# Other merge lists for two interleaved streams of a fused four-layer network

## The diff under test

The five lists of `ORDER` are replaced by others. They come from a further search that takes the mean of each segment's measured durations, where the lists before took the median. The number of segments of each engine and stream, each stream's own order on each engine, and all instructions, waits and addresses stay. The first line of each list shows how the lists differ (the rest of each is replaced in the same way):

```diff
     pe=(2498, int(""
-        "444822181410880258c01020810000335b7b7fb76bb60450b74eddace45a55a981c92142240a7cdd464838a13656dea0b3e9"
+        "82098021069a828004621690000000009f1bbbeb75fb308215f4edd5ca252d7ab0325209244067d54f9103921da7959485de"
...
     act=(1741, int(""
-        "888040194410648209080404e67ff6f67bbef2ab0492a31941100e002110a576bda6f5c23a11356d5141fab51ffffa80826a"
+        "4410040760c3008aa20800001b33fddf66fbed511aa16a246c1101a002085b56db526f766a1084dd19c28f9b62fffee40426"
...
     dve=(2030, int(""
-        "10019c448c84102064c044501430ad2f6ecce5e711071e9739cba21341769d70d150b9b21d1c1e314e2edafd8332312308e7"
+        "80564488caa40d01143182040087296e7659be718066e8f3ac4a52b40f59d6950d0ba99f0291e319cee31bf8c3a80384997e"
...
     pool=(610, int(""
-        "84c56482d685653532821a33934b77e63fb25c04a2531b1afc0ff65229612d4362fbbb1f8db49519a8887db362b52a42162b"
+        "2004c2f24c154962b529821327c3697bed1fb55408a4524eb2fc0ff55249519643657bb71fb34c8d51a920b79763352a821a"
...
     sp=(26, int(""
-        "e0e573", 16)))
+        "396d95", 16)))
```

More of the change, by code:

```diff
@@ L83 @@
-        "85a5b1dde9ffdee5f1e3dad7eff38b448248a058fa73ca13121c38edb4839f4ffffffd67ef77ddffbfff2a38d2db79531010"
-        "15fd17f99eaa89608ea7dff", 16)),
-    act=(1741, int(""
-        "888040194410648209080404e67ff6f67bbef2ab0492a31941100e002110a576bda6f5c23a11356d5141fab51ffffa80826a"
[L87 to L90, removed]
@@ L91 @@
-    dve=(2030, int(""
-        "10019c448c84102064c044501430ad2f6ecce5e711071e9739cba21341769d70d150b9b21d1c1e314e2edafd8332312308e7"
[L93 to L97, removed]
+        "82098021069a828004621690000000009f1bbbeb75fb308215f4edd5ca252d7ab0325209244067d54f9103921da7959485de"
@@ new lines @@
+        "b736a0942d75d4a0100c5f67bde6dff4bec0800125395a462e424050906575fcf03880041a0f46cb3fadfd7dcf0f86d1ef7f"
+        "ee672e70af66fddffbe3839181550147bbdaa2688183c5b454885debd9d324a86aed501000c5ed7b79bbf72dfc142070ee65"
+        "ba28649dfffe1c41520264804a41003302d9f9bb6fabafbfce3c63e7fe6df4eddacb494abab02d181488405f68e56902c48b"
+        "0cf6d4a2ffb6f58dfaaea85a9d64054038bf55795ecac142150c8ed4b4884353c6bffce42c81d1010000002abf1f7faeb75f"
+        "485a671ddd5ffdee6f2d959b7f7fb8d8501512050f377ca251112837df48293ff7ffffed7def7ddffff7f3238d2daf552004"
@@ new lines @@
+        "42bf61ff99d3a82644eeb5ff", 16)),
+    act=(1741, int(""
+        "4410040760c3008aa20800001b33fddf66fbed511aa16a246c1101a002085b56db526f766a1084dd19c28f9b62fffee40426"
+        "b95aa4b21022b0a780e0024eb0d4fddf79fffbfebc9c2a747f7fdc30e80c118210848ecced443f6e5c0a294dc5418fb371bf"
+        "f7a62ac77ccf12452af9c09af0004080916ab93f7bfdebfffefbdad2ec10aa28cc220160020824c7db753fdcd35732c2dace"
+        "2c3c7d2c5fa452c70b7cd20869c4eb8f6a00040001f39e7bbecffefbffc5d8e19a7fbd0f01104a011025146fbf02cfffffef"
+        "f79fde7ff1f1874bef4905b9437ee049d7f", 16)),
@@ new lines @@
+    dve=(2030, int(""
+        "80564488caa40d01143182040087296e7659be718066e8f3ac4a52b40f59d6950d0ba99f0291e319cee31bf8c3a80384997e"
+        "0b37f36ce7ddd9f0ccc547428ce84265021091110506eaf0a00c56fe71f4a1fefaa55af4c5f3afff4f03cfc9ab345e59f345"
+        "50c18d0ee506fe2b3123011d86e2cd7edb2de6dddef6f598e98c623c918a526485284600400085cddb6b7fcf592ffe4e6e8f"
+        "3ac7c04b40f3f2695150dc389e2a171453bc9d6fcf90ade31e44cbafe1e33b46d94f37c63991d4c1a41a35d4b22451400001"
+        "680136dd9b94d3c8f3717ff3cf951eb77f97547595468d66af340ac3091cfd915bffffdf37f9cffefbff1e31c71a77f000da"
+        "cf9fd", 16)),
@@ L98 @@
     pool=(610, int(""
-        "84c56482d685653532821a33934b77e63fb25c04a2531b1afc0ff65229612d4362fbbb1f8db49519a8887db362b52a42162b"
-        "936abfef29e2d841784938a97a33fa9512c28e49fffeb67fd1d", 16)),
+        "2004c2f24c154962b529821327c3697bed1fb55408a4524eb2fc0ff55249519643657bb71fb34c8d51a920b79763352a821a"
+        "27935b77ef29ea64233908d4aa7633fb4512924ca9fffe73f7d1d", 16)),
     sp=(26, int(""
-        "e0e573", 16)))
+        "396d95", 16)))
 def weave(program, order):
```

## The program it belongs to

```python
x = x + L0_xattn(ctx, norm(x))   # 16 heads of 64, keys: context and latents
x = x + L0_attn(norm(x))         # gated linear recurrence
x = x + L0_ffn(norm(x))          # linear layer with routed low-rank experts
x = x + L1_xattn(norm(x), ctx)
x = x + L1_attn(norm(x))         # linear attention, 16 heads of 8
x = x + L1_ffn(norm(x))          # causal attention with rotary positions, then 4 experts, top 2
x = x + L2_xattn(ctx, norm(x))   # 8 heads of 64, keys: context and latents
x = x + L2_attn(norm(x))         # windowed attention
x = x + L2_ffn(norm(x))          # 8 experts, top 1, with capacity
x = x + L3_xattn(norm(x), ctx)
x = x + L3_attn(norm(x))         # convolution, state space scan, gate
x = x + L3_ffn(norm(x))          # 8 experts, top 1
```

## Baseline

| | before |
| --- | --- |
| median of 3 runs | 2424.98 us (2421.55 to 2429.14) |
| time of the profiled execution | 2427.39 us |
| its span | 2425.6 us |
| TensorE matmul (PE), busy | 2312.0 us, 95% |
| TensorE weight load (PEld), busy | 1567.8 us, 65% |
| VectorE (DVE), busy | 1490.3 us, 61% |
| ScalarE (ACT), busy | 1163.5 us, 48% |
| GpSimd (POOL), busy | 916.8 us, 38% |
| mean granted TensorE clock | 0.991 |
| chain that ended last | PE 75%, DVE 16%, issue 3%, ACT 3%, POOL 3% |

### Profiler output for the unedited kernel

One profiled execution on the slowest core, in us unless ns is written; L12 is line 12 of the kernel. 1 busy time (PEld: TensorE's weight loads), 2 busy tenths in 40 slices (PEclk: granted clock), 3 DMA queues, 4 the chain that ended last, 5 costly groups with the idle time before them and its releaser, 6 DMA issues.

```text
span 2425.6 us, 41921 instructions
## 1 busy us (share of the span) xinstructions
PE 2312.0 (95%) x16426; PEld 1567.8 (65%) x16426; DVE 1490.3 (61%) x4040; ACT 1163.5 (48%) x2998; POOL 916.8 (38%) x853
## 2 busy tenths in 40 slices
PE   9999989999989999999999999999999999999998
PEld 6766656666766665666666675666666666666665
DVE  6457566666575567666564567756665555665653
ACT  5544334555445533445644453545555445354543
POOL 5334353433234336434332444543323243544310
PEclk9999999999999999999999999999999999999999
DMA  5000000000000000000000000000000000000000
GB/s 235 1 1 1 1 14 1 10 1 27 1 1 1 1 1 10 18 10 1 19 1 1 1 1 5 10 14 10 10 5 1 1 1 1 1 1 1 2 1 14
DMA packets 6821, 26.57 MB, mean 11 GB/s; under 512 B 864, under 2 KB 992, under 8 KB 5984
## 3 DMA queue, kind: packets, MB, share of 16 engines
q1 hardware_dynamic: 6624, 23.89, 2.7%
HBM read 21.79 MB, written 2.10 MB: 10 GB/s over the span
## 4 chain that ended last, share of the span: by engine, by line
PE 75%; DVE 16%; issue 3%; ACT 3%; POOL 3%; DMA 0%; POOLq 0%; DVEq 0%; SPq 0%
PE ps L486 9%; PE ps L499 8%; PE ps L549 7%; PE ps L518 6%; PE ps L510 4%; PE ps L889 4%; PE ps L628 4%; PE ps L603 3%; PE ps L471 3%; PE ps L596 3%; PE ps L650 3%; PE ps L601 3%; PE ps L677 2%; PE ps L846 2%; DVE P L1405 2%
## 5 line engine op out<-in xcount | busy, mean ns | idle before, releaser
L1919 POOL TENSOR_TENSOR P<-P,small 128x384 f32<-128x384 f32 x384 | 316.1, 845 | 564.0 <-DVE small L1430 564.0
L1140 ACT ACTIVATE P<-ps,small 128x192 f32<-128x192 f32 x768 | 315.0, 425 | 134.3 <-DVE small L1422 132.8
L1892 POOL TENSOR_TENSOR small<-small,mhalf 128x4 f32<-128x4 f32 x112 | 126.5, 1130 | 511.9 <-DVE small L1410 255.2
L499 PE MATMUL ps<-kvT,big 128*128 128x192 f32 x1536 | 311.4, 333 | 4.5 <-DVE big L1439 1.8
L499 PEld LDWEIGHTS ps<-kvT,big 128*128 128x128 f32 x1536 | 248.8, 190 | 74.9 <-issue 45.1
L1422 DVE TENSOR_REDUCE small<-ps 128x2 f32<-128x384 f32 x384 | 208.3, 550 | 108.8 <-PE ps L499 100.4
L486 PEld LDWEIGHTS ps<-wts,P 128*128 128x128 f32 x1920 | 232.3, 192 | 45.3 <-issue 30.6
L486 PE MATMUL ps<-wts,P 128*128 128x128 f32 x1920 | 247.8, 278 | 3.8 <-DVE P L1827 2.1
L2009 POOL TENSOR_TENSOR P<-T 128x512 f32<-128x512 f32 x96 | 125.4, 1306 | 197.2 <-DVE T L1709 128.2
L518 PEld LDWEIGHTS ps<-value,big 128*128 128x128 f32 x1536 | 178.6, 192 | 28.3 <-issue 18.6
L518 PE MATMUL ps<-value,big 128*128 128x128 f32 x1536 | 188.0, 278 | 0.1
(11 more groups left out here) (287 smaller groups left out, 4495.6 us busy)
## 6 DMA issues: line engine op xcount, KB each, us to landing
ctok<-ctok_dram SPq DMA_DIRECT2D x8, 512.0 KB, 4.1
ctxT<-ctx_dram SPq DMA_DIRECT2D x8, 512.0 KB, 4.1
wts<-weights_dram SPq DMA_DIRECT2D x1, 2530.0 KB, 23.3
wts<-weights_dram SPq DMA_DIRECT2D x1, 2189.0 KB, 17.8
X<-x_dram SPq DMA_DIRECT2D x8, 256.0 KB, 3.5
big<-fold_dram SPq DMA_DIRECT2D x2, 1024.0 KB, 8.5
out_dram<-X SPq DMA_DIRECT2D x8, 256.0 KB, 2.3
wts<-weights_dram SPq DMA_DIRECT2D x1, 1536.0 KB, 25.8
```

Source lines behind the costliest of these rows:

```text
L499: m = pe.matmul(ps[s][:, at:at + KEYS], big[s][:, BANK * b + 128 * p:BANK * b + 128 * p + 128], kvT[s][:, keys_at(b):keys_at(b) + KEYS], s ...
L1140: m = act.activation(probs(s, b // 2)[:, to:to + KEYS], ps[s][:, at:at + KEYS], ACT.Exp, bias=small[s][:, 4 * e + p:4 * e + p + 1], accum_ ...
L1892: pool.tensor_tensor(rstd(s, name, n), variance(s, name, n), mhalf[:, 0:n], ALU.pow).then_inc(*sig("rstd", s))
L1919: m = pool.tensor_tensor(view, view, over(small[s][:, at:at + 2], 2, [128, 2, KEYS]), ALU.mult)
```

## Timing with the edit

Run time stayed within half a per cent, down by 0.28%.

| | before | after |
| --- | --- | --- |
| median of 20 runs | 2424.64 us (2418.77 to 2429.72) | 2418.38 us (2412.43 to 2420.76) |
| ratio | | 0.9972, 95% interval 0.9965 to 0.9979 |
| time of the profiled execution, span | 2427.39, 2425.6 us | 2419.10, 2417.3 us |
| TensorE matmul, busy | 2312.0 us | 2312.5 us |
| TensorE idle (span less busy) | 113.6 us | 104.8 us |

The kernel is faster by 6.3 us, 0.28%. TensorE's busy time is the same within 0.5 us, and the clock of the two profiled executions too, so the 8.3 us between the spans are TensorE's idle time, 8.8 us less.

The account below looks back on a forecast made before the run. TensorE was taken to bound the kernel nearly everywhere, busy 2312.0 of 2425.6 us. Covering 6 us more of the rescale wait, with scattered waits cancelling, gave 2425.0 - 6 = 2419 us, range 2404 to 2437 us.

Parts of the forecast that it names:

- Only idle time can move: TensorE, whole kernel: no instruction, wait or byte changes, so 2312.0 us busy stay and only 113.6 us of idle time can move.
- 6 us net: TensorE's waits, whole kernel: 6 us less at the transposes' wait for the rescale, nothing net elsewhere, giving 2419 us.
- the scattered waits: TensorE's other, smaller waits across the kernel: what the new lists win and lose there was to cancel.
- The covered part: Transposes L471 waiting for VectorE's rescale L1405: new lists cover about a sixth of 38.7 us more, 6 us.
- The sixth: Share of the 38.7 us wait of L471 for L1405 that the new lists were to cover additionally, 6 us.
- largely covered already: Chain behind the rescale: mostly hidden by other matmuls already, since all TensorE waits are under 5% of the span.
- Evenly along the kernel: Whole kernel: one total gain of 6 us for the new lists, with no split between earlier and later parts.
- The chain that no order shortens: Norm's rescale: VectorE, GpSimd, VectorE, TensorE keeps its length; an order can only put the other stream's matmuls over it.
- The slower side: Late GpSimd or VectorE segments ahead of needed ones: 17 more waits, 19 us, 2444 us; slower by over 0.3%: chance 0.24.

## Afterwards

### Why the prediction was right, and where it was not

**The main cause.** The kernel went from 2424.64 to 2418.38 us because the new order cuts the wait of TensorE's transposes (L471) for a layer norm's rescale on VectorE (L1405), which itself stands behind GpSimd's inverse root (L1892, 1.02 us in the median). It lays the other stream's matmuls over that wait, and in some places the rescale itself is shorter, as no GpSimd multiplication lies beside it any more. That wait fell from 38.7 us in 34 times to 24.7 us in 28, while TensorE's busy time stayed (2312.0 and 2312.5 us). With the rescale no longer waiting for the root, the kernel took 2398.62 us with the old lists and 2398.30 us with the new: with most of this wait gone from both, the new lists are worth 0.3 us over the whole kernel. That 0.3 us is itself a balance: in these two kernels the new lists save 3.9 us of idle time up to 1215 us and lose 3.4 us behind, against 11.9 us and 3.1 us with the root in place. So this wait is the larger part of the gain, about 8 of 11.9 us, and not all of it.

**Only idle time can move.** The prediction said that TensorE's 2312.0 us stay and that the gain must come out of 113.6 us of idle time. That held for this change: busy time stayed within 0.5 us and 104.8 us of idle time are left. It is no rule for other orders or edits, as the busy time moves with the granted clock: it was 2312.0 us at 0.991, 2307.9 us at 0.993 (the new lists in the first half alone) and 2302.3 us at 0.994 (the old lists and the rescale ahead of the root).

**6 us net.** It took 6 us off the 38.7 us wait and let the scattered waits cancel, which gave 2419 us against a measured 2418.38 us. The total was right and the two terms were not, so that it came out so close is luck: the two misses, 8 us and 5.2 us, point opposite ways. The covered part was mis-sized: 14.0 us, a good third of the wait and not a sixth. And the scattered waits did not cancel: idle time outside this wait rose from 74.9 to 80.1 us, 5.2 us, so that 8.8 us of idle time were gained in the traces. The sixth had no row behind it. That all waits together are under 5% of the span, which the prediction took as a sign that the chain is largely covered already, does not say how much of the 38.7 us another order can still cover.

**Evenly along the kernel.** The prediction treated the lists as one and said nothing of where they differ in quality. With the new lists for the first half of each engine's segments alone the kernel took 2413.11 us, 11.1 us less than before and 5.3 us below the kernel after. Most of these 5.3 us go with the clock: among runs with a mean of 0.994 the kernel after is 1.7 us slower than that splice. In the traces TensorE's idle time up to 1215 us fell from 59.2 to 47.3 us, and behind that it rose from 54.4 to 57.5 us. With the new lists for the last 48 in 100 of the segments alone it took 2435.47 us, 11.2 us more than before; 3.2 us of that are waits at the splice itself, and a lower granted clock is in it too. Why the later part of the new lists is worse was not looked into further.

**The chain that no order shortens.** The prediction took the chain VectorE, GpSimd, VectorE, TensorE as fixed and left an order only the power to cover it. This step failed in part. The root did keep its length, 126.5 us for 112 operations in both traces. But the rescale takes 0.69 us alone and 1.75 us where a GpSimd multiplication of 512 columns starts just ahead of it, and an order decides which. In a norm near 302 us it went from 1.75 to 0.69 us between the two kernels, and all rescales together from 100.9 to 95.5 us. In the kernel with the old lists whose rescale goes ahead of the root they are 72.3 us, and the median on one input (Z) is 0.68 us, where it was 1.22 us. The Trainium skill, page "SBUF — State Buffer", section "SBUF: two separate sides", says that a VectorE operation with two SBUF inputs and a GpSimd operation that reads SBUF take a shared port pair in turn, whichever starts first holding it to its end. The trace agrees in this place: before, GpSimd's L2009 started at 302.13 us and ended at 303.39 us, and the rescale, started at 302.19 us, ended 0.55 us later; after, no GpSimd operation lay beside it, and it took 0.69 us.

**The slower side.** It was to come from late segments put ahead of needed ones, 19 us. This did happen in part: idle time outside this wait rose by 5.2 us over the whole kernel, for example the waits of L499 for the exponential from 1.8 to 4.5 us. It is smaller than the cover gained.

### What to carry to other kernels

When one engine is busy 95% of the time, add up its waits by what they wait for, and test the largest by making its producer cheap under both orders: here that took the distance between two orders from 6.3 us to 0.3 us. Then look at the halves as well, for a small difference can be a balance: here 3.9 us won and 3.4 us lost were left. An order found by a search is not equally good everywhere. Compare the idle time by stretches, and splice two orders at a point that both pass through: the better half alone gave 11.1 us where the whole gave 6.3 us (9.7 and 8.0 us among runs of one granted clock). And follow TensorE for some us past a wait that has gone: near 320 us 1.75 us went and 1.83 us came in its place.

### What the runs showed of the hardware

Runs of one kernel differ in time as their granted clock does. Runs of the kernel before with a mean clock of 0.989 took 2430.2 us on average (4 runs), with 0.991 2427.8 us (4), with 0.995 2419.7 us (4). The waits differ less, as far as pairs of traces with one order up to 1215 us show. Up to there TensorE was busy for 1155.82 us in the kernel before and for 1155.85 us in the kernel that shares its lists up to there, but for 1167.67 us in the kernel after and 1166.19 us in the one that shares its lists, 1.5 us apart. At an equal clock of 0.991 before and after lie 8.0 us apart (2427.8 and 2419.8 us), close to the 8.8 us of idle time. The medians, 6.3 us apart, mix different clocks. The clock can be an effect of the order too, so both figures are given.

A wait of TensorE can cost more than its length. In the kernel with the splice late in the lists, two waits of 2.18 and 0.97 us were followed by a stretch from 1235 to 1245 us with a mean granted clock of 0.76:

```profile
1225.00:1235.00 10.00, 6.88 (x39) 4.69 (x38) 5.32 (x19) 3.26 (x11) 5.17 (x8) 0.90 0.00 0
1235.00:1245.00 10.00, 9.96 (x40) 7.19 (x41) 2.72 (x4) 2.35 (x4) 0.00 (x0) 0.76 0.00 1
1245.00:1255.00 10.00, 10.00 (x48) 6.42 (x47) 6.32 (x9) 4.37 (x7) 0.00 (x0) 1.00 0.01 2
```

Sixteen L518 matmuls took 3.00 us in it and 2.05 us just ahead of it. TensorE's clock there fell from 2.4 to 1.2 GHz for part of the stretch and came back: cut finer, the granted clock is 0.50 from 1236 to 1238 us and 1.00 from 1240 to 1241 us. In the kernel before, a wait of 2.75 us near 331 us was followed by the same, 0.50 from 332.6 to 333.6 us, and 32 matmuls of L800 behind it took 2.98 us. In the kernel after, the same wait is 2.02 us, the clock stays at 1.00, and they take 1.96 us. The Trainium skill, page "TensorE: Matmul & The Clock Gate", section "What's actually happening", gives these two states, and a third one only where three or more cores of a die run dense matmuls; this kernel runs on one core. The trace agrees: the 0.76 is a mean over both levels, and the finer rows show 0.50 and 1.00.
